# A projection that streams the table past loaded weights, in two halves of TensorE's columns

## The edit

The projection swaps its operands: the weights (64 columns) are loaded, and the turned table (128 columns) streams past them; the two blocks of a step go to the two halves of TensorE's columns, and so to the two halves of PSUM's partitions. Taking the result out of PSUM becomes a 32x32-block transpose. Row and group of an index become one 16-bit digit, and a key is that digit XOR a number of the partition, instead of a comparison and a product. The first table's digits are made on their own, first, and its first indices come by a load of their own. A run of 54 fp16 matmuls on ones stands at TensorE's start. Some small loads move to ScalarE's queue. The last group's chunks, but three that are turned in the loop, are turned and added after the last look-up; the estimates behind the order are changed, and there are five buffers for turned chunks instead of three.

```diff
-    TURNED = 3
+    TURNED = 5
-    FIRST_STEP, STEP, ADD, ISSUED, GATHER, LANDS = 14.5, 2.67, 0.95, 4.3, 1.28, 4.0
+    HELD = range((TGS - 1) * len(PAIRS), len(CHUNKS))
+    TURNED_BEFORE = 3
+    FIRST_STEP, STEP, ADD, ISSUED, GATHER, LANDS = 13.5, 2.64, 0.95, 4.3, 1.272, 4.3
...
-        row_bc = sb("row_bc", [P, BANKS, 2, BANK], f16)
+        row_bc = sb("row_bc", [P, BANKS, BANK], i16)
...
+            def key_of(s, q):
+                dve.tensor_scalar(key[:, s % 2, q * BANK:(q + 1) * BANK], row_bc[:, q, :], part_key[:, 0:1], None,
+                                  ALU.bitwise_xor).then_inc(key_ready, 1)
...
-                dve.scalar_tensor_tensor(key[:, s % 2, q * BANK:(q + 1) * BANK], row_bc[:, q, LO, :],
-                                         part_row[:, 0:1], row_bc[:, q, G1, :],
-                                         ALU.is_equal, ALU.mult).then_inc(key_ready, 1)
+                key_of(s, q)
...
-                    dve.tensor_copy(own[:, j % 2, :], projected_ps[j % 2][:, 0:P]).then_inc(taken_out, 1)
+                    dve.transpose(own[:, j % 2, :].rearrange("p (r h) -> p r h", r=RUN),
+                                  projected_ps[j % 2][:, 0:P].rearrange("p (r j) -> p r j", r=RUN)).then_inc(taken_out, 1)
...
+            def run_up():
+                pe.wait_ge(ones16_ready, 1)
+                for _ in range(RUN_UP):
+                    pe.matmul(looked_ps[BANKS - 1][:, 0:P], ones16[:, :], ones16[:, :], start=True, stop=True)
...
-                for b in range(GROUP_BLOCKS):
                     for d in range(DBLKS):
-                        last = pe.matmul(projected_ps[j % 2][0:rows, b * UNITS:(b + 1) * UNITS], turned[:, d, b, :],
-                                         w_bd[:, (GATHERED + s) * DBLKS + d, :], start=d == 0, stop=d == DBLKS - 1)
+                        for b in range(GROUP_BLOCKS):
+                            last = pe.matmul(projected_ps[j % 2][b * UNITS:(b + 1) * UNITS, 0:P],
+                                             w_bd[:, (GATHERED + s) * DBLKS + d, :], turned[:, d, b, :],
+                                             start=d == 0, stop=d == DBLKS - 1)
...
+            run_up()
+            for n in range(BANKS):
+                spread_keys(n)
             project(0)
...
-                if waiting is not None:
+                if waiting is not None and waiting < HELD[0]:
                     add_chunk(waiting)
                 waiting = chunk_of_step[j]
-            if waiting is not None:
-                add_chunk(waiting)
+            add_chunk(HELD[0])
+            add_chunk(HELD[1])
             for n in range(BANKS):
                 add_picked(n)
-                if 0 < n <= len(late_chunks):
-                    add_chunk(late_chunks[n - 1])
-            for n in late_chunks[BANKS - 1:]:
+                add_chunk(HELD[2 + n])
+            for n in HELD[2 + BANKS:]:
                 add_chunk(n)
```

More of the change, by code:

```diff
@@ L66, in embedding_mlp_kernel @@
     STEEP = 1024.0
-    LO, G1, HH, E1, DIGITS = 0, 1, 2, 3, 4
+    SPACE = 16
+    KEY, NONE, HH, E1, DIGITS = 0, 1, 2, 3, 4
     assert GROUP_ROWS == 1024 and BLOCK == 512 and P < REST <= H * SUB
@@ L74, in embedding_mlp_kernel @@
     DENSE_STEP = 5
-    FIRST_STEP, STEP, ADD, ISSUED, GATHER, LANDS = 14.5, 2.67, 0.95, 4.3, 1.28, 4.0
+    HELD = range((TGS - 1) * len(PAIRS), len(CHUNKS))
+    TURNED_BEFORE = 3
+    FIRST_STEP, STEP, ADD, ISSUED, GATHER, LANDS = 13.5, 2.64, 0.95, 4.3, 1.272, 4.3
     chunk_of_step, taken = [], 0
     for j in range(STEPS):
-        tg, pair = CHUNKS[min(taken, len(CHUNKS) - 1)]
+        tg, pair = CHUNKS[taken]
         last_gather = (tg * T4 + T4 - 1) * GATHERED + PAIRS[pair][-1] + 1
-        allowed = j > DENSE_STEP + 3 and j % GROUPS in (2, 5, 8, 11) or \
-            tg == LAST_TG and (j % GROUPS < WHOLE or j == STEPS - 1)
-        here = taken < len(CHUNKS) and allowed and FIRST_STEP + STEP * j + ADD * taken >= ISSUED + GATHER * last_gather + LANDS
+        allowed = j > DENSE_STEP + 3 and j % GROUPS in (2, 5, 8, 11) or tg == LAST_TG and j % GROUPS < WHOLE
+        here = taken < HELD[TURNED_BEFORE] and allowed and \
+            FIRST_STEP + STEP * j + ADD * min(taken, HELD[0]) >= ISSUED + GATHER * last_gather + LANDS
         chunk_of_step.append(taken if here else None)
         taken += here
-    late_chunks = range(taken, len(CHUNKS))
-    assert all(CHUNKS[n][0] == LAST_TG for n in late_chunks)
+    assert taken == HELD[TURNED_BEFORE]
     def columns(j):
@@ L113, in embedding_mlp_kernel @@
         sparse_sb = sb("sparse_sb", [P, TILES * F], i32)
+        first_sb = sb("first_sb", [P, F], i32)
         dense_sb = sb("dense_sb", [P, TILES, SUB])
@@ L153, in embedding_mlp_kernel, with of_digits @@
         row_index = sb("row_index", [P, TILES, GATHERED], i32)
-        local_wrap = sb("local_wrap", [P, TILES, LOOKED_UP])
-        local_wrapped = sb("local_wrapped", [P, TILES, LOOKED_UP])
+        picked = sb("picked", [P, B])
+        def of_digits(n):
+            return picked[:, n * LOOKED_UP * TILES:(n + 1) * LOOKED_UP * TILES].rearrange("p (s t) -> p s t", t=TILES)
+        local_wrap, local_wrapped = (of_digits(n).rearrange("p s t -> p t s") for n in range(2))
+        h_whole, h_apart, h_moved = (of_digits(n) for n in range(2, 5))
+        blk_q1, run_h, q0_h, above, groups_above = (of_digits(n).bitcast(i32) for n in range(5, 10))
         local = sb("local", [P, LOOKED_UP, TILES], i32)
-        stretched = sb("stretched", [P, LOOKED_UP, TILES], i32)
-        whole = sb("whole", [P, LOOKED_UP, TILES])
+        key_digit = sb("key_digit", [P, LOOKED_UP, TILES], i32)
         beyond = sb("beyond", [P, LOOKED_UP, TILES])
@@ L203, in embedding_mlp_kernel @@
         zero_ready = sem("zero_ready")
+        ones16_ready = sem("ones16_ready")
         ones_ready = sem("ones_ready")
@@ L210, in embedding_mlp_kernel @@
         spread_ready = sem("spread_ready")
-        lo_in_psum = sem("lo_in_psum")
-        group_in_psum = sem("group_in_psum")
-        group_taken = sem("group_taken")
+        keys_in_psum = sem("keys_in_psum")
+        keys_taken = sem("keys_taken")
+        digits_zeroed = sem("digits_zeroed")
         first_columns = sem("first_columns")
@@ L249, in embedding_mlp_kernel @@
         TABLE_LOADS = 3
-        STORE_STEP = 1
+        RUN_UP = 54
+        STORE_STEP = 2
+        ROWS_STEP = 4
         SUM_STEP = 1
         LAST_COLUMNS_STEP = 6
-        KEY_STEP = 7
+        KEY_STEP = 8
         DENSE_WEIGHTS = 4 + 4 + 4
@@ L262, in looked_weights, with load_digits @@
             queue.dma_start(w_bd[rows, cols, q * H_TOP:(q + 1) * H_TOP], tw1_v[:, cols, :]).then_inc(loaded, DMA)
+        def load_digits(queue, s, k, to, loaded):
+            of = digits_dram[s:s + 1, k, 0:].to_broadcast([P, BANKS * 2 * BANK])\
+                .rearrange("p (q k n) -> p q k n", q=BANKS, k=2)
+            queue.dma_start(to.rearrange("p q (k n) -> p q k n", k=1), of[:, :, 0:1, :]).then_inc(loaded, DMA)
         block = ctx.enter_context(nc.Block())
@@ L280, in load_table @@
                   .then_inc(table_loaded[s % 2], DMA)
[L282 to L288, removed]
             def load_h(s):
-                load_digits(s, 1, 1, h_bc[:, s % 2, :, :].rearrange("p q (k n) -> p q k n", k=1), h_loaded[s % 2])
+                load_digits(sp, s, 1, h_bc[:, s % 2, :, :], h_loaded[s % 2])
             def load_ends(s):
@@ L389, in _, with take_key @@
             looked_weights(act, 3, (0, 1), weights_first)
[L391 to L394, removed]
+            for q in range(QS):
+                act.dma_start(b1_sb[q * H_BOT:(q + 1) * H_BOT, :], b1.rearrange("(h o) -> h o", o=1))\
+                   .then_inc(dense_weights, DMA)
+            act.dma_start(w2T[:, :], w2.rearrange("h d -> d h"), allow_slow_non_contiguous=True).then_inc(dense_weights, DMA)
+            act.dma_start(b2_sb[:, :], b2.rearrange("(h o) -> h o", o=1)).then_inc(dense_weights, DMA)
+            act.dma_start(tw1_dense[:, :], tw1[F * D:F * D + D, :]).then_inc(dense_weights, DMA)
+            act.dma_start(tb1_row[:, :], tb1.rearrange("(o h) -> o h", o=1)).then_inc(dense_weights, DMA)
+            def take_key(n):
+                act.wait_ge(keys_in_psum, n + 1)
+                act.activation(row_bc[:, ORDER[n], :], looked_ps[ORDER[n]][:, :], ACT.Copy).then_inc(keys_taken, 1)
             def columns_of(j, cols, made):
@@ L426, in high @@
                 act.activation(parts[:, j % SLOTS, 0, :], (diff if g else own)[:, j % 2, :], ACT.Copy).then_inc(high_ready, 1)
-            high(0)
-            for n in range(BANKS - 1):
-                take_group(n)
             act.wait_ge(bias_ready, 1)
             for n, q in enumerate(ORDER):
-                if n == 1:
-                    take_group(BANKS - 1)
+                if n == 0:
+                    take_key(0)
+                    take_key(1)
+                elif n < BANKS - 1:
+                    take_key(n + 1)
```

(121 more changed lines are left out.)

67 lines of the change are left out of this document (21 added, 46 removed).

## What the kernel has to compute

```python
dense_out = jnp.maximum(dense_x @ w1 + b1, 0.0) @ w2 + b2            # (2048, 64)
emb = jax.vmap(lambda t, idx: t[idx], in_axes=(0, 1), out_axes=1)(tables, sparse_x)
interaction = jnp.concatenate([emb.reshape(2048, -1), dense_out], axis=1)
logits = jnp.maximum(interaction @ tw1 + tb1, 0.0) @ tw2 + tb2       # tw1 (1728, 16)
return jax.nn.sigmoid(logits)
```

## Where the time went without the edit

| | before |
|---|---|
| time, median of 3 | 372.06 us (369.88 to 372.19) |
| profiled execution, its own time | 370.71 us |
| its span | 368.9 us |
| busy: PE, DVE, ACT, POOL | 96%, 72%, 67%, 74% |
| chain that ended last | PE 90% (look-up 53%, projection 25%, chunks 9%) |
| gathers | 272, 988 ns each |
| granted TensorE clock, mean | 0.984 |

### Its profile

One profiled execution on the slowest core, in us unless ns is written; L12 is line 12 of the kernel. 1 busy time (PEld: TensorE's weight loads), 2 busy tenths in 40 slices (PEclk: granted clock), 3 DMA queues, 4 the chain that ended last, 5 costly groups with the idle time before them and its releaser, 6 DMA issues.

```text
span 368.9 us, 6175 instructions
## 1 busy us (share of the span) xinstructions
PE 355.4 (96%) x2166; PEld 309.6 (84%) x2166; DVE 266.9 (72%) x648; ACT 247.1 (67%) x245; POOL 272.0 (74%) x286
## 2 busy tenths in 40 slices
PE   1899999999999999999999999999999999999996
PEld 1687788888888888888888888888888888888895
DVE  8767467677877687768876877688668867886481
ACT  1869667875977587757875777578757875787300
POOL 6777777777777777777777777777777777777750
PEclk9999999999999999999999999999999999999985
DMA  8899999828942894389527962797369633232320
GB/s 209 61 283 297 250 167 296 226 27 222 324 80 25 212 329 85 24 178 328 119 28 161 320 143 27 149 295 182 28 137 328 159 56 26 26 28 28 25 22 3
DMA packets 60330, 54.51 MB, mean 148 GB/s; under 512 B 20236, under 2 KB 54924, under 8 KB 59276
## 3 DMA queue, kind: packets, MB, share of 16 engines
q1 hardware_dynamic: 48828, 45.03, 42.1%
q0 software_dynamic: 8704, 8.93, 23.4%
q10 hardware_dynamic: 2768, 0.16, 0.5%
HBM read 53.94 MB, written 0.16 MB: 147 GB/s over the span
## 4 chain that ended last, share of the span: by engine, by line
PE 90%; SPq 4%; DMA 2%; ACT 1%; DVE 1%; issue 1%; ACTq 0%
PE looked_ps L775 53%; PE projected_ps L758 25%; PE hidden_ps L798 6%; PE last_ps L798 3%; DMA table_end<-in_L_rec_tables 2%; PE looked_ps L787 2%; SPq L262 1%; PE hidden_ps L833 1%; ACT onehot L399 1%; SPq L312 1%; SPq L310 0%; DVE tableT L577 0%; PE last_ps L833 0%; SPq L270 0%; SPq L313 0%
## 5 line engine op out<-in xcount | busy, mean ns | idle before, releaser
L378 POOL DMA_INDIRECT emb<-in_L_rec_tables,row_index x272 | 268.7, 988 | 83.8 <-issue 82.6
L399 ACT ACTIVATE onehot<-key,bias 128x2048 fp32r<-128x2048 f16 (+1 forms) x111 | 216.8, 1956 | 44.0 <-PE looked_ps L775 44.0
L775 PE MATMUL looked_ps<-onehot,parts 128*128 128x512 f32 x864 | 226.6, 404 | 0.0
L775 PEld LDWEIGHTS looked_ps<-onehot,parts 128*128 128x128 f32 x864 | 155.2, 190 | 28.9 <-DVE picked_sum L613 0.9
L758 PEld LDWEIGHTS projected_ps<-w_bd,tableT 128*128 128x128 f32 (+1 forms) x936 | 117.3, 188 | 17.8 <-issue 10.7
L758 PE MATMUL projected_ps<-w_bd,tableT 128*128 128x64 f32 (+1 forms) x936 | 117.3, 269 | 8.7 <-DVE tableT L577 8.2
L577 DVE STREAM_TRANSPOSE tableT<-table 128x512 f32<-128x512 f32 x108 | 76.0, 704 | 2.2 <-DMA table_end<-in_L_rec_tables 1.8
L582 DVE COPY own<-projected_ps 128x128 f32<-128x128 f32 x108 | 29.8, 276 | 44.9 <-PE projected_ps L758 44.7
L426 ACT ACTIVATE parts<-diff 128x128 fp32r<-128x128 f32 x99 | 29.4, 297 | 30.3 <-DVE diff L587 17.7
L602 DVE TENSOR_TENSOR parts<-diff,parts 128x128 fp32r<-128x128 f32 x99 | 28.7, 290 | 19.5 <-ACT parts L426 16.8
L587 DVE TENSOR_TENSOR diff<-own 128x128 f32<-128x128 f32 x99 | 28.9, 292 | 3.1
(11 more groups left out here) (99 smaller groups left out, 77.0 us busy)
## 6 DMA issues: line engine op xcount, KB each, us to landing
table<-in_L_rec_tables SPq DMA_DIRECT2D x8, 3072.0 KB
row_bc<-digits_dram SPq DMA_DIRECT2D x8, 1024.0 KB, 5.0
h_bc<-digits_dram SPq DMA_DIRECT2D x9, 512.0 KB, 8.8
emb<-in_L_rec_tables,row_index POOLq DMA_INDIRECT x272, 4.7
e_bc<-digits_dram SPq DMA_DIRECT2D x18, 128.0 KB, 6.5
table<-in_L_rec_tables SPq DMA_DIRECT2D x1, 1536.0 KB
table<-in_L_rec_tables SPq DMA_DIRECT2D x1, 1024.0 KB, 7.5
table<-in_L_rec_tables SPq DMA_DIRECT2D x1, 512.0 KB, 4.2
```

Of the source, the lines that this page charges most:

```text
L378: pool.indirect_dma_start(out=emb[:, tg % BUFFERS, f, t4 * D:(t4 + 1) * D], out_offset=None, in_=rows_v, in_offset=bass.IndirectOffsetOnAx ...
L399: act.activation(onehot[:, j % SLOTS, cols], key[:, s % 2, cols], ACT.Sigmoid, bias=bias[:, g:g + 1], scale=STEEP).then_inc(made, 1)
L775: last = pe.matmul(looked_ps[q][:, :], parts[:, j % SLOTS, part, :], onehot[:, j % SLOTS, q * BANK:(q + 1) * BANK], start=g == 0 and part ...
```

## Measured

Faster: a run takes 1.5% less time than it did.

The changed kernel takes 366.86 us (median of 4 runs, 365.66 to 366.92) against 372.12 us of the kernel before in the same runs: a ratio of 0.985, 95% interval 0.982 to 0.989. It is faster by 5.3 us. The profiled execution has a span of 363.8 us, 5.1 us less than before.

A forecast was written before the change was run, and what follows sets the result against it. TensorE paced the steady state; once relieved, the gathers would set the end, capping that gain at about 5 us. With 1 to 2 us from cheaper keys, 372 less about 6.5 us gave 365.5 us, range 360 to 370 us.

The forecast's parts named there:

- The halves overlap: TensorE's projection: if passes on two column halves overlap, it takes about 0.65 us at best, some 0.75 us with imperfect pairs.
- the bad case: TensorE's projection without overlap: eight new passes of 139 ns in sequence, 1.12 us.
- The slower way out: Column halves do not overlap: each projection 0.28 us more, 30 us over the steps, ending near 395 us; slower by over 1%: 0.13.
- What the projection saves in a step: TensorE's steady state: 0.1 to 0.2 us less per step, times 108 steps, 10 to 20 us.
- imperfect pairs: TensorE's projection: overlapping passes pair imperfectly, so it takes some 0.75 us instead of about 0.65 us at best.
- 70 ns: Time of an old projection pass with 32 loaded columns, used to get 0.36 ns for a loaded column.
- The early start: Kernel start: warm start and the one digit take 2 to 4 us from a first look-up at 14.54 us.
- Then the gathers set the end: Kernel end: with TensorE relieved, time follows by about 5 us, no further, since gathers then limit it.
- The cap: Kernel end: the gathers leave 5 us of gain, however much more TensorE is relieved.
- Faster gathers through lighter keys: VectorE's cheaper keys may let the gathers issue a little faster, some 1 to 2 us.

## Looking back

### Why the prediction was right, and where its reasons were not

**The main cause of the measured gain is the new projection on TensorE.** Put alone into the kernel before, it brought 372.54 to 367.76 us, 4.8 of the 5.3 us; put back alone in the changed kernel, the time rose from 366.86 to 374.44 us, above the kernel before. All the rest of the change without it was worth nothing (0.5% slower, 0.2 to 0.8%), and on top of it the medians differ by 0.9 us. What it does is shorten the step: from the 17th look-up to the 109th, the changed kernel and the kernel with the new projection alone both take 255.2 us, the kernel before 264.4 us.

**The halves overlap: right.** The prediction took eight passes of 0.139 us in sequence (1.12 us) for the bad case, and about 0.65 us for overlapping halves. (That figure is not worked out: half of 1.12 is 0.56, and the example that it was taken from, four passes in 0.67 instead of 0.94 us, would give 0.80.) From start to start the projection takes 0.59 us where it took 0.80. The two passes of a pair start 7 ns apart, and eight take 0.44 us instead of 0.9. The slower way out, some 395 us, did not come; its own figures, 372 and 30 us, make 402 before the smaller gains are taken off.

**What the projection saves in a step: the low end of the forecast, for a reason that was not seen.** Forecast were 0.1 to 0.2 us in each of 108 steps; a step went from 2.72 to 2.63 us, 0.09 us or 9.7 us in all. The forecast put the loss on imperfect pairs. The loss is at the borders between the look-up's full-width passes and the projection's half-width ones: of the 0.45 us that the overlap saves, some 0.35 us are lost there, in gaps before and behind the projection. With the projection cut in two, so that TensorE went over twice in a step, the step grew by 0.36 us and the kernel took 396.25 us. The Trainium skill (TensorEngine Tiling (Array Packing), Key Properties) says that a change of the tiling mode drains TensorE; the trace agrees, with 0.36 us for going over and back. The kernel before had shown it: behind full-width passes a look-up took 1.88 us, and 2.04 us behind the 32-column passes of a table's 13th step, the very passes from which the forecast took its 70 ns.

**The early start: forecast 2 to 4 us, measured none.** The first look-up starts 4.3 us earlier (10.24 instead of 14.54 us), but the ninth 1.1 us later (42.71 instead of 41.59 us). In between TensorE waits 2.04 us for VectorE, which is making digits, and 3.70 us behind ScalarE, which stands 6.13 us until the digits have been stored; then it runs for 3.4 us at a granted clock of 0.50. ScalarE's stand came with the change, which moved the load of the stored digits from SyncE to ScalarE. This is read from the trace and the programs; no run moved that wait.

**"Then the gathers set the end": this step of the argument fell.** The prediction capped the gain at 5 us, since the gathers would set the end from there on. With the last 17 gathers left out, so that the last was issued 21 us earlier, the kernel still took 364.65 us, only 2.2 us less; and in the changed kernel TensorE waits behind its last look-up for 0.53 us in all. The gathers are one of two limits that lie close together; the other is TensorE itself. The cap was also added up wrongly: it counts from 360.15 us, when the last two chunks were turned in the kernel before, to TensorE's end at 365.3 us, but TensorE's twelve passes for these chunks (2.65 us) come behind, which leaves some 2.5 us (an estimate). That the kernel gained 5.3 us all the same goes with a last gather that was issued 4.3 us earlier.

What TensorE did in place of waiting: it ends its look-ups 11.75 us earlier, and 6.0 us of that go into the stretch behind them. Three more chunks were put there (2.5 us of work where they stood before, among the steps), and there TensorE runs at half the granted clock. A chunk of eight passes takes 0.93 us or less at 1.00 (2.4 GHz) and 1.79 us at 0.50 (1.2 GHz). The changed kernel spends 18.8 us behind the last look-up where the kernel before spent 12.8 us. So 11.75 less 6.0, less 0.7 us behind TensorE's end, makes the 5.1 us by which the span fell. The forecast time was near the measured one because this loss is about as large as the cap that was assumed in its place, and that is luck. How much a steady clock would give back was not tried; with the last group's first chunks added in the steps again, two of the three went there and the kernel took 365.65 us, too near to 366.86 to decide it.

**Faster gathers through lighter keys: open.** A gather went from 988 to 972 ns and the last was issued 4.3 us earlier, more than the 1 to 2 us of the forecast. In the two runs with old keys (the kernel before, and it with the new projection) a gather took 988 and 981 ns, in five with new keys 964 to 975 ns; but in the run with the projection cut in two, with new keys as well, it took 983 ns, so the keys are not all of it. The run that was to bring back the keys' old cost brought back only 53 ns of some 370 a key, so the cause is not shown. What the pace is worth is open too: with the projection alone, at 981 ns, the last gather still came 2.0 us earlier than before.

### What to carry to other kernels

When small matmuls are moved into halves of TensorE's columns, count the borders to the full-width matmuls as well as the passes: here some 0.35 us for each pair of borders took back most of the 0.45 us that the overlap saved. Going over twice as often cost 0.36 us more in a step; so such work should gain from few long blocks, with fewer borders, which was not tried here. And when a stretch at the end waits for something else, look at what the engine's own work there would take by itself at the clock that it has in that stretch, before the something else is called the limit; leaving out the last transfers showed it in one run.

### What the runs showed of the hardware that was not expected

- Two matmul passes with 64 loaded columns each, written to different halves of PSUM's partitions, overlap: they start 7 ns apart, a pair every 0.11 us, and eight passes of 128 streamed fp32 columns with their borders take 0.59 us from the first one's start to that of the look-up. Going from full-width to half-width passes and back costs 0.36 us.
- After the last look-up the granted clock fell from 1.00 to 0.50 while TensorE had work throughout: 4.88 us busy of 5 just before it fell, and 5.00 of 5 after, in the kernel before; without the last 17 gathers, where TensorE waited for nothing there, it fell as well. The passes in that stretch stream 64 or 16 columns, those of the look-up 512. Whether that is the cause was not tried.
- VectorE made a key of 128x512 int16 from one tensor in 365 ns, from two tensors by an XOR in 418 ns, and the old fp16 form with two tensors and two operations took 736 ns.
